# Attention scores by pairs of heads against their own 64 keys, and weighted values as alternating row halves

## The chip, the cores and the metric

One core of one Trainium2 chip runs the whole program. The metric is device time in microseconds for one execution, lower is better. The engines are PE (TensorE, matrix products; its weight loads are listed as PEld), DVE (VectorE), ACT (ScalarE), POOL (GpSimd) and SP (SyncE, which here only issues DMAs).

## What is computed

A gated cross-attention block followed by a gated mixture-of-experts block, for 64 sequences of 64 tokens with 256 channels. The change touches only the attention part. With 16 query heads, 4 key/value heads (each serves 4 query heads) and a head size of 128:

```python
q = (layernorm(x) @ Wq + bq)   # [64 seq, 64 tok, 16 heads, 128]
k = (ctx @ Wk + bk)            # [64 seq, 64 keys, 4 heads, 128]
v = (ctx @ Wv + bv)
k = repeat(k, 4); v = repeat(v, 4)
q = rmsnorm(q) * qn_w;  k = rmsnorm(k) * kn_w
scores = einsum('bhsd,bhed->bhse', q, k) / sqrt(128) + mask
probs = softmax(scores)
out = einsum('bhse,bhed->bhsd', probs, v) @ Wo
x = x + tanh(g_xattn) * out
...
x = x + tanh(g_ffn) * moe(layernorm(x))
```

Each sequence attends only to its own 64 keys.

## The kernel before

`attention_pass` works on tiles of 128 tokens, which are two sequences b = 0 and 1 of 64 tokens each; there are 32 tiles t. Each engine runs the function `step(k, p, t)` once a tile, in an order written out by hand, and the engines meet only at semaphores. A step of PE is software-pipelined over three tiles:

- `project(t, j)` for j = 0 to 5: keys, four groups of four query heads, values. Each is two contraction halves times three products (high by high, high by low, low by high: every 32-bit number is split into a high and a low part), 128x512, into one of the five PSUM banks of `work`.
- between them the transposes of `xn2` (tile t-2, two instructions, line 799), then `turn_probs(t-1, 0)` and `turn_probs(t-1, 1)` (line 761), the transposes of the probabilities, eight heads each.
- `weighted_values` of tile t-1, in the order g = 0, 1, then the transposes of the next tile's input (line 696) and two 9-column products for the router (line 819), then g = 2, 3. One g is a key/value head with its four query heads.
- the transposes of query and key heads of tile t, `turn_qk(t, j)`, j = 0 to 4 (line 725), between which the output projection of tile t-1, `output_heads(t-1, g)`, takes 12 products of 256 columns for each g. `scores(t, 0)` comes right after `turn_qk(t, 4)`, then `output_heads(t-1, 3)`, then `scores(t, 1)`. The u in `scores(t, u)` is a half of the heads (8 of 16).

In `scores`, the stationary operand is one head's 128 tokens (both sequences) and the moving operand all 128 keys of the tile, so half of each 128x128 result, the products of one sequence's tokens with the other's keys, is never read. DVE takes the two useful blocks in `take_scores` (line 563, two instructions of 64 partitions), and finds the maxima (`largest_scores`). POOL subtracts them (`shift`), ACT takes exponents, DVE sums and inverts (`sums`, whose last instruction writes `row_inv`), POOL normalises (`normalise_probs`, line 338).

After its transposition a pair of heads lies in the partitions as even head in rows 0 to 63 and odd head in rows 64 to 127. The values of sequence b lie in rows 64b to 64b+63 of `v_own`. So half of the products need the values of a sequence in the other rows. SP copies them there by two DMAs a tile, `v_other<-v_own`, after POOL has written the low part of the values (`v_split`), and PE waits for the copy (`v_swapped`).

After the weighted values ACT copies each bank into `ot_h` (line 469) and DVE writes the remainder into `ot_l` (line 652). `output_heads(t-1, g)` waits until g+1 of these four remainders are there (`o_split`).

Other lines that are named below: DVE adds the bias to each projection (`add_bias`, 544), writes `xn2` (617), `qt_l` (531) and `kt_l` (656); ACT takes squares for the root mean square (`squares`, 405) and writes `pt_h` (413), the high part of the transposed probabilities; POOL computes and applies the norm (`rms_norm`, 349 and 354). DVE's line 669 adds the attention's result to x once a tile and so marks the tiles.

After the attention pass `ffn_pass` follows, which the change leaves alone.

Of the kernel before, what the change touches and what calls it, by code (L numbers as in the profile page):

```python
# [17 lines left out]
F32 = mybir.dt.float32  # L18
# [9 lines left out]
P = 128  # L28
# [38 lines left out]
def attention_pass(nc, ins, kept, scratch):  # L67
# [10 lines left out]
    with ExitStack() as es:  # L78
# [36 lines left out]
        v_other = sb("v_other", [P, 2, 2, KVF], F32R)  # L115
        qt_h, qt_l = sb("qt_h", [P, NH, P], F16), sb("qt_l", [P, NH, P], F16)
# [44 lines left out]
        v_swapped = [sem(f"v_swapped{i}") for i in range(2)]  # L161
# [5 lines left out]
        pv_done, o_high, o_split = sem("pv_done"), sem("o_high"), sem("o_split")  # L167
# [66 lines left out]
        def _(sp):  # L234
# [34 lines left out]
            def step(k, p, t):  # L269
# [118 lines left out]
        def _(act):  # L388
# [21 lines left out]
            def probs_high(t, u):  # L410
                act.wait_ge(p_turned, t * 2 + (u - 1))
                wait_for(act, pv_done, t * 4 - 4)
                act.activation(pt_h[:, u, :, :], turn[:, 1 - u, :].rearrange("p (i n) -> p i n", i=GQ),
                               ACT.Copy).then_inc(p_high, 1)
# [12 lines left out]
            def step(k, p, t):  # L427
# [31 lines left out]
                for g in range(NKV):  # L459
                    if g == 2 and has(t, 1):  # L460
                        x_highs(t + 1)
                    if g == 2 and has(t, -2):
                        act.wait_ge(lg_done, t - 1)
                        act.activation(logits[:, bass.ds(t - 2, 1), :], yb[:, 0:NE + 1].unsqueeze(1), ACT.Copy
                                       ).then_inc(lg_taken, 1)
                    if has(t, -1):
                        act.wait_ge(pv_done, t * 4 + (g - 3))
                        wait_for(act, y_done, t - 1)
                        act.activation(ot_h[:, GQ * g:GQ * g + GQ, :],
                                       work[:, g, :].rearrange("p (i n) -> p i n", i=GQ),  # L470
                                       ACT.Copy).then_inc(o_high, 1)
                if isinstance(t, int) and t == 0:
                    act.wait_ge(w_step, 9)
                if has(t, 0):
# [5 lines left out]
                    wait_for(act, pv_done, t * 4 - 4)  # L480
                    act.activation(v_own[:, p, 0, :], v32[:, :], ACT.Copy).then_inc(v_high, 1)
                    for j in range(4):
                        if j == 1:
                            act.wait_ge(rn_ready, t * 5 + (ACT_NORM + 1))
                            for h in range(GQ):
# [6 lines left out]
                        act.activation(qt_h[:, 4 * j:4 * j + 4, :],  # L492
                                       turn[:, 1 - j % 2, :].rearrange("p (h n) -> p h n", h=4),
# [8 lines left out]
        def _(dve):  # L502
# [26 lines left out]
            def q_low(t, j):  # L529
                dve.wait_ge(qk_high, t * 5 + (j + 2))  # L530
                dve.tensor_tensor(qt_l[:, 4 * j:4 * j + 4, :],  # L531
                                  turn[:, 1 - j % 2, :].rearrange("p (h n) -> p h n", h=4),
                                  qt_h[:, 4 * j:4 * j + 4, :], ALU.subtract).then_inc(qk_split, 1)
# [21 lines left out]
            def take_scores(t, u):  # L555

                heads = slice(u * Q8, u * Q8 + Q8)
                pair = work[:, 2 * u:2 * u + 2, :].rearrange("p b (i n) -> p (b i) n", i=GQ)
                dve.wait_ge(s_done, t * 2 + (u + 1))
                wait_for(dve, p_turned, t * 2)  # L560
                for b in range(2):
                    rows, own = slice(b * SEQ, b * SEQ + SEQ), slice(b * SEQ, b * SEQ + SEQ)
                    dve.scalar_tensor_tensor(  # L563
                        probs[rows, heads, :], pair[rows, :, own], w_small[rows, 6:7],
                        mask[rows, :].unsqueeze(1).broadcast_to([SEQ, Q8, SEQ]), ALU.mult, ALU.add
                    ).then_inc(s_taken, 1)

            def largest_scores(t, u):
                heads = slice(u * Q8, u * Q8 + Q8)
                dve.wait_ge(s_taken, t * 4 + (2 * u + 2))  # L570
# [36 lines left out]
            def step(k, p, t):  # L607
# [38 lines left out]
                for g in range(NKV):  # L646
                    if g == 2 and has(t, 1):
                        x_lows(t + 1)
                    if has(t, -1):
                        heads = slice(GQ * g, GQ * g + GQ)  # L650
                        dve.wait_ge(o_high, t * 4 + (g - 3))
                        dve.tensor_tensor(ot_l[:, heads, :], work[:, g, :].rearrange("p (i n) -> p i n", i=GQ),
                                          ot_h[:, heads, :], ALU.subtract).then_inc(o_split, 1)
# [35 lines left out]
        def _(pe):  # L689
# [9 lines left out]
            def project(t, j):  # L699
# [38 lines left out]
            def weighted_values(p, g):  # L738


                u, slot = g // 2, g % 2
                rows = slice(slot * SEQ, slot * SEQ + SEQ)
                bank = work[:, g, :].rearrange("p (i n) -> p i n", i=GQ)
                for b in range(2):
                    v = v_own if b == slot else v_other
                    cols = slice(b * SEQ, b * SEQ + SEQ)
                    ins_ = three_products(
                        pe, bank[:, :, cols], v[rows, p, 0, g * HD:(g + 1) * HD], v[rows, p, 1, g * HD:(g + 1) * HD],
                        pt_h[rows, u, :, cols], pt_l[rows, u, :, cols], True, True)
                ins_.then_inc(pv_done, 1)  # L750
# [13 lines left out]
            def output_heads(t, g):  # L764
# [3 lines left out]
                pe.wait_ge(o_split, t * 4 + (g + 1))  # L768
# [19 lines left out]
            def step(k, p, t):  # L788
# [20 lines left out]
                if has(t, -1):  # L809
                    pe.wait_ge(v_swapped[pp], pk * 32 + 32)  # L810
                for g in range(NKV):
                    if g == 2 and has(t, 1):
# [3 lines left out]
                    if g == 2 and has(t, -2):  # L816
# [5 lines left out]
                    if has(t, -1):  # L822
                        if g % 2 == 0:
                            pe.wait_ge(p_split, t * 2 + (g // 2 - 1))
                        if has(t, 0):
                            pe.wait_ge(proj_taken, t * 6 + (g + 2))
                        elif g == 0:
                            pe.wait_ge(s_taken, t * 4)
                        weighted_values(pp, g)
# [858 lines left out]
```

## Time and profile before

| what | value |
|---|---|
| time, median of 3 runs | 1266.86 us (1266.26 to 1268.35) |
| span of the profiled execution, first to last instruction | 1264.7 us |
| PE busy, whole span | 1174.9 us (93%) |
| PE weight loads busy | 1045.7 us (83%) |
| DVE busy | 875.3 us (69%) |
| ACT busy | 685.9 us (54%) |
| POOL busy | 685.4 us (54%) |
| mean granted TensorE clock | 0.971 of 2.4 GHz |

The profile gives the profiled execution's span and no other time of its own; the median of the three runs lies 2.2 us above that span. A record of a matrix product covers its whole passage through the array, and the next one starts before it ends, so the distance between two starts, not the length of a record, is what one product takes. In rows that end in xN, N records are merged, and the length is that of all of them together.

### The profile page before, as it was taken

The numbers are of one execution on the slowest core, as the hardware profiler recorded it, in microseconds if no ns is written. First come the engines' busy times: TensorE is split into PE (matmuls) and PEld (weight loads), VectorE is DVE, ScalarE is ACT, GpSimd is POOL, SyncE is SP. The second block draws the span as 40 slices with busy tenths as digits, with TensorE's granted clock in tenths as the row PEclk, the third lists the DMA queues.
The fourth block names the chain that finished last, engine by engine and source line by source line (L and its number), as shares of the span: only waits on it lengthen the run. The fifth ranks groups of instructions, "written<-read, shape, count | busy, mean of one in ns | idle before, by whom it ended". The sixth has DMA issues, their size and how long they took to land. (4 is left out here: it accounts for less than half of the span.)

```text
span 1264.7 us, 28486 instructions
## 1 busy us (share of the span) xinstructions
PE 1174.9 (93%) x8650; PEld 1045.7 (83%) x8651; DVE 875.3 (69%) x1749; ACT 685.9 (54%) x2423; POOL 685.4 (54%) x881
## 2 busy tenths in 40 slices
PE   4899999999999999999999999859999999999993
PEld 3698898888889888888888988748878889898883
DVE  5778878888887887888788788536544444444474
ACT  5656765765676576577567657322333355555220
POOL 4566776776676677667667766420676000000775
PEclk9799999999999999999999999769999999999996
DMA  7122223213212311321322231163576433333375
GB/s 260 40 72 80 56 62 103 55 55 92 73 55 71 94 55 55 104 61 55 82 83 55 57 100 48 51 195 125 188 229 215 138 117 115 115 107 109 98 248 188
DMA packets 109279, 131.54 MB, mean 104 GB/s; under 512 B 11177, under 2 KB 92466, under 8 KB 108850
## 3 DMA queue, kind: packets, MB, share of 16 engines
q1 hardware_dynamic: 94194, 103.62, 27.8%
q0 software_dynamic: 6144, 16.79, 4.0%
q10 hardware_dynamic: 8896, 10.55, 2.7%
q8 instruction: 25, 0.41, 0.1%
q14 instruction: 20, 0.16, 0.0%
HBM read 63.29 MB, written 50.86 MB: 90 GB/s over the span
## 5 line engine op out<-in xcount | busy, mean ns | idle before, releaser
L405 ACT ACTIVATE sq_junk<-qk 128x128 bf16<-128x128 f32 x640 | 188.5, 298 | 89.6 <-DVE qk L544 89.4
L1161 POOL DMA_INDIRECT ex_all<-sorted_y,slot x64 | 67.7, 1058 | 209.3 <-DMA sorted_y<-raw_p 190.1
L349 POOL TENSOR_TENSOR rnorm<-meansq,neg_half 128x4 f32<-128x4 f32 x160 | 161.7, 1011 | 12.5
L62 PE MATMUL yb<-wo_h,ot_h 128*128 128x256 f32 x512 | 155.3, 303 | 0.0
L331 POOL TENSOR_TENSOR probs<-probs,row_max 128x512 f32<-128x512 f32 x64 | 69.0, 1077 | 151.4 <-DVE row_max L571 151.4
L531 DVE TENSOR_TENSOR qt_l<-turn,qt_h 128x512 f16<-128x512 f32 x128 | 85.6, 689 | 90.5 <-ACT qt_h L492 90.3
L64 PE MATMUL yb<-wo_h,ot_l 128*128 128x256 f32 x512 | 145.1, 283 | 0.0
L63 PE MATMUL yb<-wo_l,ot_h 128*128 128x256 f32 x512 | 144.5, 282 | 0.0
L354 POOL TENSOR_TENSOR qk<-qk,rnorm 128x512 f32<-128x512 f32 x128 | 133.5, 1043 | 10.1
L405 ACT ACTIVATION_READ_ACCUMULATOR sq_junk<-qk 128x1 f32 x640 | 121.4, 190 | 0.0
L544 DVE TENSOR_TENSOR qk<-work,bias 128x512 f32<-128x512 f32 x160 | 106.1, 680 | 19.3 <-PE work L64 18.3
L419 ACT ACTIVATE probs<-probs 128x512 f32<-128x512 f32 x64 | 40.0, 625 | 133.3 <-POOL probs L331 133.3
L62 PE MATMUL work<-wq_h,xc_h 128*128 128x512 f32 x256 | 104.9, 410 | 1.5 <-DVE wq_l L507 1.5
L492 ACT ACTIVATE qt_h<-turn 128x512 f16<-128x512 f32 x128 | 73.1, 596 | 61.2 <-PE turn L725 58.5
L1153 POOL DMA_INDIRECT sorted_x<-xrow,slot x64 | 64.3, 1004 | 69.6 <-DVE slot L1358 46.4
L63 PE MATMUL work<-wq_l,xc_h 128*128 128x512 f32 x256 | 101.9, 398 | 0.0
L64 PE MATMUL work<-wq_h,xc_l 128*128 128x512 f32 x256 | 101.8, 398 | 0.0
L338 POOL TENSOR_TENSOR probs<-probs,row_inv 128x512 f32<-128x512 f32 x64 | 66.9, 1046 | 60.4 <-DVE row_inv L553 60.4
L63 PEld LDWEIGHTS yb<-wo_l,ot_h 128*128 128x128 f32 x512 | 98.3, 192 | 0.0
L725 PE MATMUL turn<-ident,qk 128*128 128x128 f32 x640 | 93.9, 278 | 4.5 <-DVE xc_l L526 3.4
L563 DVE SCALAR_TENSOR_TENSOR probs<-work,w_small,mask 64x512 f32<-64x512 f32 x128 | 95.7, 747 | 3.3 <-PE work L64 1.2
L62 PEld LDWEIGHTS yb<-wo_h,ot_h 128*128 128x128 f32 x512 | 97.8, 191 | 0.2 <-issue 0.2
(218 smaller groups left out, 3830.2 us busy)
## 6 DMA issues: line engine op xcount, KB each, us to landing
v_other<-v_own SPq DMA_DIRECT2D x64, 256.0 KB, 3.7
sorted_x<-zeros SPq DMA_DIRECT2D x32, 288.0 KB, 3.0
raw_p<-sorted_x SPq DMA_DIRECT2D x36, 256.0 KB, 2.7
sorted_y<-raw_p SPq DMA_DIRECT2D x36, 256.0 KB, 2.2
xt<-in_x_dram SPq DMA_DIRECT2D x32, 128.0 KB, 2.1
ct<-in_ctx_dram SPq DMA_DIRECT2D x32, 128.0 KB, 2.2
xr<-in_x_dram SPq DMA_DIRECT2D x32, 128.0 KB, 2.8
x_scratch<-x SPq DMA_DIRECT2D x32, 128.0 KB, 3.1
```

What stands on the lines that cost most here:

```text
L62: eng.matmul(out, stat_hi, mov_hi, start=first, stop=False)
L63: eng.matmul(out, stat_hi, mov_lo, start=False, stop=False)
L64: return eng.matmul(out, stat_lo, mov_hi, start=False, stop=last)
L331: pool.tensor_tensor(probs[:, heads, :], probs[:, heads, :], row_max[:, heads].unsqueeze(2).broadcast_to([P, Q8, SEQ]), ALU.subtract).then ...
L349: pool.tensor_tensor(rnorm[:, s], meansq[:, s], neg_half[:, s], ALU.pow).then_inc(rn_ready, 1)
L354: pool.tensor_tensor(part, part, rnorm[:, s].unsqueeze(2).broadcast_to([P, 4, HD]), ALU.mult).then_inc(normed, 1)
L405: ins_ = act.activation(sq_junk[:, col:col + HD], qk[:, col:col + HD], ACT.Square, scale=1.0 / QK_GAIN, accum_out=sumsq[:, 4 * j + h:4 * j ...
L492: act.activation(qt_h[:, 4 * j:4 * j + 4, :], turn[:, 1 - j % 2, :].rearrange("p (h n) -> p h n", h=4), ACT.Copy).then_inc(qk_high, 1)
L531: dve.tensor_tensor(qt_l[:, 4 * j:4 * j + 4, :], turn[:, 1 - j % 2, :].rearrange("p (h n) -> p h n", h=4), qt_h[:, 4 * j:4 * j + 4, :], AL ...
L544: dve.tensor_tensor(dst, work[:, bank_of[j], :], bias[:, col:col + BANK], ALU.add).then_inc(proj_taken, 1)
L563: dve.scalar_tensor_tensor(probs[rows, heads, :], pair[rows, :, own], w_small[rows, 6:7], mask[rows, :].unsqueeze(1).broadcast_to([SEQ, Q8 ...
L725: ins_ = pe.transpose(turn[:, bank, i * P:i * P + P], qk[:, col + i * HD:col + (i + 1) * HD], ident[:, :])
```

## The change

`scores` now makes one product for a pair of heads and one sequence: the stationary operand is two heads of 64 tokens (128 columns), the moving operand the 64 keys of that sequence. `qt_h` and `qt_l` are laid out as sequence, head, token for that. The result has the even head's tokens in rows 0 to 63 and the odd head's in rows 64 to 127, and all of it is read: `take_scores` is one instruction of 128 partitions. The scores of a half u fill one bank (2 + u) where they filled two. The blocks of `probs` are in the order pair, sequence, so that after the transposition the partitions are the two sequences' keys, the same rows in which `v_own` has their values. `v_other`, its DMAs and the semaphore `v_swapped` are gone. `weighted_values(p, u)` alternates between rows 0 to 63 (b = 0, bank 2u) and rows 64 to 127 (b = 1, bank 2u + 1). Both banks of a half u are finished together, and `output_heads(t-1, g)` waits for two remainders with g = 0 and 1 and for four with g = 2 and 3.

```diff
@@ tiles, semaphores
-        v_other = sb("v_other", [P, 2, 2, KVF], F32R)
-        qt_h, qt_l = sb("qt_h", [P, NH, P], F16), sb("qt_l", [P, NH, P], F16)
+        qt_h, qt_l = sb("qt_h", [P, 2, NH, SEQ], F16), sb("qt_l", [P, 2, NH, SEQ], F16)
@@ SP
-                    wait_for(sp, v_split, t + 1)
-                    wait_for(sp, pv_done, t * 4 - 4)
-                    half = P // 2
-                    sp.dma_start(v_other[0:half, p, :, :].bitcast(F32), v_own[half:P, p, :, :].bitcast(F32)).then_inc(v_swapped[p], 16)
-                    sp.dma_start(v_other[half:P, p, :, :].bitcast(F32), v_own[0:half, p, :, :].bitcast(F32)).then_inc(v_swapped[p], 16)
@@ ACT
                     if has(t, -1):
-                        act.wait_ge(pv_done, t * 4 + (g - 3))
-                        wait_for(act, y_done, t - 1)
-                        act.activation(ot_h[:, GQ * g:GQ * g + GQ, :],
-                                       work[:, g, :].rearrange("p (i n) -> p i n", i=GQ),
-                                       ACT.Copy).then_inc(o_high, 1)
+                        for b in range(2):
+                            act.wait_ge(pv_done[b], t * 2 + (u - 1))
+                            wait_for(act, y_done, t - 1)
+                            act.activation(ot_h[:, u * Q8:u * Q8 + Q8, b * SEQ:b * SEQ + SEQ],
+                                           work[:, 2 * u + b, :].rearrange("p (i n) -> p i n", i=Q8),
+                                           ACT.Copy).then_inc(o_high, 1)
@@ DVE, take_scores
-                for b in range(2):
-                    rows, own = slice(b * SEQ, b * SEQ + SEQ), slice(b * SEQ, b * SEQ + SEQ)
-                    dve.scalar_tensor_tensor(
-                        probs[rows, heads, :], pair[rows, :, own], w_small[rows, 6:7],
-                        mask[rows, :].unsqueeze(1).broadcast_to([SEQ, Q8, SEQ]), ALU.mult, ALU.add
-                    ).then_inc(s_taken, 1)
+                dve.scalar_tensor_tensor(
+                    probs[:, heads, :], work[:, 2 + u, :].rearrange("p (i n) -> p i n", i=Q8), w_small[:, 6:7],
+                    mask[:, :].unsqueeze(1).broadcast_to([P, Q8, SEQ]), ALU.mult, ALU.add
+                ).then_inc(s_taken, 1)
@@ PE, project
-                if j == 1:
-                    wait_for(pe, s_taken, t * 4 - 2)
                 if j == 3:
-                    wait_for(pe, s_taken, t * 4)
+                    wait_for(pe, s_taken, t * 2 - 1)
+                if j == 4:
+                    wait_for(pe, s_taken, t * 2)
@@ PE, scores
-                for place in range(Q8):
-                    g, i = 2 * u + place % 2, place // 2
-                    h, at_ = g * GQ + i, (place % 4) * P
-                    ins_ = three_products(pe, work[:, 2 * u + place // 4, at_:at_ + P], qt_h[:, h, :], qt_l[:, h, :],
-                                          kt_h[:, g, :], kt_l[:, g, :], True, True)
+                for pair in range(GQ):
+                    h = u * Q8 + 2 * pair
+                    g = h // GQ
+                    for b in range(2):
+                        own = slice(b * SEQ, b * SEQ + SEQ)
+                        at_ = (2 * pair + b) * SEQ
+                        ins_ = three_products(pe, work[:, 2 + u, at_:at_ + SEQ],
+                                              qt_h[:, b, h:h + 2, :], qt_l[:, b, h:h + 2, :],
+                                              kt_h[:, g, own], kt_l[:, g, own], True, True)
@@ PE, weighted_values
+                for half in range(2):
+                    g = 2 * u + half
+                    pairs = slice(2 * half, 2 * half + 2)
+                    dims = slice(g * HD, (g + 1) * HD)
+                    products = ((0, pt_h), (0, pt_l), (1, pt_h))
+                    for n, (low, pt) in enumerate(products):
+                        for b in range(2):
+                            rows = slice(b * SEQ, b * SEQ + SEQ)
+                            ins_ = pe.matmul(work[:, 2 * u + b, half * 2 * P:(half + 1) * 2 * P],
+                                             v_own[rows, p, low, dims], pt[rows, u, pairs, :],
+                                             start=n == 0, stop=n == 2)
+                            if half == 1 and n == 2:
+                                ins_.then_inc(pv_done[b], 1)
@@ PE, output_heads
-                pe.wait_ge(o_split, t * 4 + (g + 1))
+                pe.wait_ge(o_split, t * 4 + (2 * (g // 2) + 2))
@@ PE, step
-                    pe.wait_ge(v_swapped[pp], pk * 32 + 32)
+                    pe.wait_ge(v_split, t)
```

The first place is on PE, the weighted values of the first half of the heads in the tile loop, before the change. Each line is one instruction (its weight load is not listed).

```order
L761 MATMUL turn<-ident,probs 128x128 x3
L62 MATMUL work<-pt_h,v_own 128x4x64 [waits proj_taken,p_split,v_swapped0]
L63 MATMUL work<-pt_l,v_own 128x4x64
L64 MATMUL work<-pt_h,v_own 128x4x64
L62 MATMUL work<-pt_h,v_other 128x4x64
L63 MATMUL work<-pt_l,v_other 128x4x64
L64 MATMUL work<-pt_h,v_other 128x4x64
L62 MATMUL work<-pt_h,v_other 128x4x64 [waits proj_taken]
L63 MATMUL work<-pt_l,v_other 128x4x64
L64 MATMUL work<-pt_h,v_other 128x4x64
```

The same place of the changed kernel:

```order
L764 MATMUL turn<-ident,probs 128x128 x3
L749 MATMUL work<-pt_h,v_own 128x256 [waits proj_taken,p_split,v_split]
L749 MATMUL work<-pt_h,v_own 128x256
L749 MATMUL work<-pt_l,v_own 128x256 x2
L749 MATMUL work<-pt_h,v_own 128x256 x4
L749 MATMUL work<-pt_l,v_own 128x256 x2
L749 MATMUL work<-pt_h,v_own 128x256 x2
```

There are twelve instructions in both (before, three more of `v_own` follow the nine shown). Before, six instructions of one row half come ahead of six of the other; now each line's neighbours are of different row halves, and the wait in the middle has gone to the head.

The second place is on DVE, from the scores of the first half of the heads to those of the second, before the change:

```order
L563 SCALAR_TENSOR_TENSOR probs<-work,w_small,mask 64x512 [waits p_turned,s_done]
L563 SCALAR_TENSOR_TENSOR probs<-work,w_small,mask 64x512
L570 REGISTER_ALU
L571 TENSOR_REDUCE row_max<-probs 128x8 [waits s_taken]
L667 ISA [waits y_done]
L57 REGISTER_ALU [waits xr_in1]
L669 SCALAR_TENSOR_TENSOR x1<-yb,tanh_g,xr 128x256 [waits x1_out1]
```

And of the changed kernel:

```order
L557 SCALAR_TENSOR_TENSOR probs<-work,w_small,mask 128x512 [waits p_turned,s_done]
L565 TENSOR_REDUCE row_max<-probs 128x8 [waits s_taken]
L664 ISA [waits y_done]
L57 REGISTER_ALU [waits xr_in1]
L666 SCALAR_TENSOR_TENSOR x1<-yb,tanh_g,xr 128x256 [waits x1_out1]
```

One instruction stands where two stood, and what follows it is the same.

## Rows read from the trace of the kernel before

**Rows 1.** Busy time by engine in one tile: PE, PEld, DVE, ACT, POOL, clock, DMA share, GB/s.

```profile
400.00:424.47 24.47, 23.98 (x195) 21.41 (x195) 20.09 (x38) 15.84 (x63) 16.87 (x24) 1.00 0.26 71
```

**Rows 2.** DVE's line 669 in order of time, first and 31st tile: start, length.

```profile
69.34 0.48 DVE L669 SCALAR_TENSOR_TENSOR x<-yb,tanh_g,xr 128x256 f32<-128x256 f32 x1
...
802.38 0.48 DVE L669 SCALAR_TENSOR_TENSOR x<-yb,tanh_g,xr 128x256 f32<-128x256 f32 x1
```

**Rows 3.** PE in order of time, one tile: start, length, idle before and its releaser.

```profile
406.71 1.03 PE L725 MATMUL turn<-ident,qk 128*128 128x128 f32 x8
407.58 0.22 PE L62 MATMUL work<-kt_h,qt_h 128*128 128x128 f16 x1
...
408.87 0.22 PE L64 MATMUL work<-kt_h,qt_l 128*128 128x128 f16 x1
...
415.78 0.40 PE L64 MATMUL work<-wq_h,xc_l 128*128 128x512 f32 x1
416.67 0.44 PE L799 MATMUL yb<-ident,xn 128*128 128x128 f32 x2 [0.49 <-DVE xn L617]
...
419.73 0.60 PE L761 MATMUL turn<-ident,probs 128*128 128x128 f32 x4
...
422.10 0.38 PE L62 MATMUL work<-pt_h,v_own 64*128 64x256 f32 x1
...
422.45 0.39 PE L62 MATMUL work<-pt_h,v_other 64*128 64x256 f32 x2
...
423.14 0.27 PE L64 MATMUL work<-pt_h,v_own 64*128 64x256 f32 x1
...
423.84 0.51 PE L819 MATMUL yb<-gate_t,x2t 128*128 128x9 f32 x4
...
425.94 0.36 PE L62 MATMUL yb<-wo_h,ot_h 128*128 128x256 f32 x1
```

**Rows 4.** DVE in order of time, the same tile, same columns.

```profile
407.98 1.29 DVE L531 TENSOR_TENSOR qt_l<-turn,qt_h 128x512 f16<-128x512 f32 x2 [1.18 <-ACT qt_h L492]
409.18 1.52 DVE L563 SCALAR_TENSOR_TENSOR probs<-work,w_small,mask 64x512 f32<-64x512 f32 x2
...
415.00 1.29 DVE L544 TENSOR_TENSOR qk<-work,bias 128x512 f32<-128x512 f32 x2
416.21 0.41 DVE L617 TENSOR_SCALAR xn<-x,moments,rstd 128x256 f32<-128x256 f32 x1
...
424.49 1.29 DVE L652 TENSOR_TENSOR ot_l<-work,ot_h 128x512 fp32r<-128x512 f32 x2
```

**Rows 5.** ACT in order of time, the same tile, same columns.

```profile
415.81 0.31 ACT L405 ACTIVATE sq_junk<-qk 128x128 bf16<-128x128 f32 x1 [2.60 <-DVE qk L544]
...
420.45 0.60 ACT L413 ACTIVATE pt_h<-turn 128x512 fp32r<-128x512 f32 x1
...
423.87 1.06 ACT L469 ACTIVATE ot_h<-work 128x512 fp32r<-128x512 f32 x2
```

**Rows 6.** POOL in order of time, the same tile, same columns.

```profile
405.27 1.04 POOL L354 TENSOR_TENSOR qk<-qk,rnorm 128x512 f32<-128x512 f32 x1
...
419.04 1.04 POOL L338 TENSOR_TENSOR probs<-probs,row_inv 128x512 f32<-128x512 f32 x1 [0.38 <-DVE row_inv L553]
```

**Rows 7.** Groups by line and shape on DVE: busy us, mean ns, idle before.

```profile
L563 DVE SCALAR_TENSOR_TENSOR probs<-work,w_small,mask 64x512 f32<-64x512 f32 x128 | 95.7, 747 | 3.3 <-PE work L64 1.2
...
L656 DVE SCALAR_TENSOR_TENSOR kt_l<-turn,w_small,kt_h 128x512 f16<-128x512 f32 x32 | 23.7, 741 | 0.0
```

**Rows 8.** Groups by line and shape, weight loads of 32-bit and f16 operands.

```profile
L63 PEld LDWEIGHTS yb<-wo_l,ot_h 128*128 128x128 f32 x512 | 98.3, 192 | 0.0
...
L63 PEld LDWEIGHTS work<-kt_l,qt_h 128*128 128x128 f16 x512 | 50.7, 99 | 0.4
```

**Rows 9.** Weight loads in order of time, in the weighted values.

```profile
422.44 0.19 PEld L62 LDWEIGHTS work<-pt_h,v_other 64*128 64x128 f32 x2
```

**Rows 10.** DMA issues by line, KB each, us from issue to landing.

```profile
v_other<-v_own SPq DMA_DIRECT2D x64, 256.0 KB, 3.7
```

More of the change, by code:

```diff
@@ L166, in attention_pass @@
         p_turned, p_high, p_split = sem("p_turned"), sem("p_high"), sem("p_split")
-        pv_done, o_high, o_split = sem("pv_done"), sem("o_high"), sem("o_split")
+        pv_done = [sem(f"pv_done{b}") for b in range(2)]
+        o_high, o_split = sem("o_high"), sem("o_split")
         y_done, x1_ready = sem("y_done"), sem("x1_ready")
@@ L458, in step @@
                     act.activation(tanh_g[:, :], kept["gates"][:, :], ACT.Tanh).then_inc(gates_done, 1)
-                for g in range(NKV):
-                    if g == 2 and has(t, 1):
+                for u in range(2):
+                    if u == 1 and has(t, 1):
                         x_highs(t + 1)
-                    if g == 2 and has(t, -2):
+                    if u == 1 and has(t, -2):
                         act.wait_ge(lg_done, t - 1)
@@ L645, in step @@
                     x_statistics(k + 1, p, t + 2)
-                for g in range(NKV):
-                    if g == 2 and has(t, 1):
+                for u in range(2):
+                    if u == 1 and has(t, 1):
                         x_lows(t + 1)
                     if has(t, -1):
[L650 to L653, printed above, removed]
+                        heads = slice(u * Q8, u * Q8 + Q8)
+                        for b in range(2):
+                            own = slice(b * SEQ, b * SEQ + SEQ)
+                            dve.wait_ge(o_high, t * 4 + (2 * u + b - 3))
+                            dve.tensor_tensor(ot_l[:, heads, own],
+                                              work[:, 2 * u + b, :].rearrange("p (i n) -> p i n", i=Q8),
+                                              ot_h[:, heads, own], ALU.subtract).then_inc(o_split, 1)
                 if has(t, 0):
@@ L729, in scores @@
             def scores(t, u):
-                for place in range(Q8):
-                    g, i = 2 * u + place % 2, place // 2
-                    h, at_ = g * GQ + i, (place % 4) * P
-                    ins_ = three_products(pe, work[:, 2 * u + place // 4, at_:at_ + P], qt_h[:, h, :], qt_l[:, h, :],
-                                          kt_h[:, g, :], kt_l[:, g, :], True, True)
-                ins_.then_inc(s_done, 1)
[L738 to L750, printed above, removed]
+                for pair in range(GQ):
+                    h = u * Q8 + 2 * pair
+                    g = h // GQ
+                    for b in range(2):
+                        own = slice(b * SEQ, b * SEQ + SEQ)
+                        at_ = (2 * pair + b) * SEQ
+                        ins_ = three_products(pe, work[:, 2 + u, at_:at_ + SEQ],
+                                              qt_h[:, b, h:h + 2, :], qt_l[:, b, h:h + 2, :],
+                                              kt_h[:, g, own], kt_l[:, g, own], True, True)
@@ new lines, in scores, with weighted_values @@
+                ins_.then_inc(s_done, 1)
+            def weighted_values(p, u):
+                for half in range(2):
[4 more added lines that the diff above has]
+                    for n, (low, pt) in enumerate(products):
+                        for b in range(2):
+                            rows = slice(b * SEQ, b * SEQ + SEQ)
[4 more added lines that the diff above has]
+                                ins_.then_inc(pv_done[b], 1)
@@ L809, in step @@
                 if has(t, -1):
-                    pe.wait_ge(v_swapped[pp], pk * 32 + 32)
-                for g in range(NKV):
-                    if g == 2 and has(t, 1):
+                    pe.wait_ge(v_split, t)
+                for u in range(2):
+                    if u == 1 and has(t, 1):
                         if not has(t, -1):
@@ L815, in step @@
                         turn_tile(np_, t + 1)
-                    if g == 2 and has(t, -2):
+                    if u == 1 and has(t, -2):
                         pe.wait_ge(x2_split, t - 1)
```

29 lines of the change are left out of this document (13 added, 16 removed).

## Prediction, before the changed kernel had run

> **What bounds the kernel now.** The busy shares come first. In one tile of 24.47 us PE is busy 23.98 us, DVE 20.09, POOL 16.87, ACT 15.84, at the full clock [rows 1]. The tiles repeat: from the first to the 31st line 669 there are (802.38 - 69.34) / 30 = 24.43 us a tile [rows 2]. So about 30 equal periods carry the change, and the question is what sets one period.
>
> PE in order of time shows it nearly without gaps, with one real wait [rows 3]. The last product of the third projection starts at 415.78, and the transposes of `xn2` at 416.67. From 416.67 to 419.73 there are two transposes (0.2 us) and 12 products of 512 columns, so one takes (3.06 - 0.2) / 12 = 0.24 us. PE was free at 416.02 and lost 0.65 us waiting for DVE. DVE's rows say why [rows 4]: from the scores at 409.18 to `xn2` at 416.21 it has no idle time long enough to be printed, and `xn2` stands behind two score takes and two bias additions. PE and DVE are therefore both close to the bound, and I read the chains through them.
>
> Four chains close on themselves once a tile:
>
> - **PE alone**: its work plus the 0.65 us.
> - **Chain A, POOL and DVE**: `turn_qk(t, 4)` on PE at 407.14 (four transposes into the row of eight at 406.71 [rows 3]), `qt_l`, the DVE sequence from 409.18, `row_inv`, then POOL from 419.04 without a gap until the last norm one tile on (405.27 + 1.04 = 406.31 [rows 6]), then `turn_qk(t, 4)`. Slack: 407.14 - 406.31 = 0.83 us.
> - **Chain B, DVE, ACT, PE**: the same DVE sequence to the first bias addition at 415.00 [rows 4], ACT's squares from 415.81 and from there ACT without a gap to `ot_h` at 423.87 [rows 5], DVE's first two `ot_l`, which end at 424.49 + 1.29 = 425.78 [rows 4], PE's first `output_heads` at 425.94 [rows 3], and PE to the next `turn_qk(t, 4)`.
> - **Chain C, PE and ACT**: PE's probability transposes end at 419.73 + 0.60 = 420.33 [rows 3], ACT's `pt_h` starts at 420.45 and ACT runs on to `ot_h` at 423.87 [rows 5], `ot_l` ends at 425.78, then PE from `output_heads` through the scores and the projections to the next probability transposes.
>
> A hand-over costs about 0.05 us: `xn2` ends at 416.62, PE starts at 416.67 [rows 3, 4]. So B has 425.94 - 425.78 - 0.05 = 0.11 us of slack at PE's door, if PE needs both remainders, and C has 420.45 - 420.33 - 0.05 = 0.07 us more at ACT's.
>
> **The change, part by part.**
>
> *Score take on DVE.* Two instructions of 64 partitions last 1.52 us together [rows 4], 747 ns each [rows 7]. One of 128 partitions and 512 elements is put at the 741 ns of the like instruction on 128 partitions [rows 7]. It saves 0.77 us, twice a tile: 1.54 us, all in the DVE sequence on which chains A and B and the `xn2` wait rest. DVE then reaches `xn2` at about 414.7, before PE wants it, so the 0.65 us go.
>
> *Scores on PE.* 48 products a tile. Now one takes (408.87 - 407.58) / 23 = 56 ns [rows 3], with 128 moving columns. Afterwards 64 columns move, under as many weight loads of 128 columns. The floor is half of it, 28 ns; if the weight load sets the pace, it is 56 ns still. An f16 weight load's record is 99 ns, a 32-bit one's 192 [rows 8]: shorter by more than the 56 ns in which a pair now fits, so the load in f16 probably is not the limit at 56, but nothing here shows it alone. I take 40 ns, near the middle. The gain, called S, is 48 x 15.5 = 0.74 us (0 to 1.34).
>
> *Weighted values.* 12 products of 256 columns for each half u, half of 0.24 us each, would take 11 x 0.12 = 1.32 us from first to last start. Measured: 423.14 - 422.10 = 1.04 us [rows 3]. The row at 422.45 is two products in 0.39 us, where a single one lasts 0.38, and their weight loads also come two at once, in 0.19 us [rows 9]. The products of the first row half's end and the second's beginning ran together: three pairs (lines 62, 63 and 64 of g = 0 and g = 1), nine steps for twelve. In full alternation there are six steps: 3 x 0.12 x 2 = 0.71 us a tile off PE (0 if it fails). The Trainium skill has the same in "TensorEngine Tiling (Array Packing)", Key Properties: different tiles of the array can run weight loads and products in parallel. Its section Gotcha 1 adds that row tiles must not share a PSUM bank at the same time; the two halves here write to banks 2u and 2u + 1.
>
> *Waits.* `output_heads(t-1, 0)` now needs two remainders instead of one; before, the second was ready 0.16 us ahead of it, so nothing shows yet. But PE will come earlier by 0.65 + S + 0.71 us and will stand there. That is where the stall goes: from `xn2` to the first `output_heads`. Behind it in PE's queue are all the query transposes, and so chains B and C.
>
> *The copy of the values.* It lands 3.7 us after issue [rows 10]. POOL's last norm ends at 406.31, the low part of the values follows it, and PE wants them at 422.10: some ten microseconds of cover. It costs nothing now and its removal gives nothing. SP no longer stands at it, which lets stores and loads start earlier; nobody waits for those. *Layouts*: `qt_h`, `qt_l`, `ot_h`, `ot_l` are written in runs of 64 elements with the same element counts; I take the same durations.
>
> **The sum.** Savings for a period, each chain by itself, with 0.10 us taken off where PE restarts after a wait:
>
> - PE alone: 0.65 + 0.71 + S = 1.36 + S
> - A: 1.54 + 0.83 - 0.05 = 2.32
> - B: 1.54 + 0.11 - 0.10 = 1.55
> - C: 0.65 + S + 0.07 + 0.11 - 0.10 = 0.73 + S
>
> The smallest counts. With S = 0.74 it is C, 1.47 us, just ahead of B. Thirty periods give 44 us; the first tile and the drain after the last, which have the score takes on their path too, some 2 us more (an estimate: 1.5 us of DVE and part of the weighted values). The profiled span of 1264.7 becomes 1218.7; with the 2.2 us between that span and the median, 1220.9. I predict **1221 us**. The weighted values' 0.71 us are in no chain but PE's own and are forecast to give nothing.
>
> **The rivals.**
>
> *R1: short scores are no faster.* The pace stays at 56 ns because the weight load sets it. S = 0, C gives 0.73 x 30 + 2 = 24 us: 1243 us. For it: 128 weight columns a product are unchanged. Against it: rows 8 as read above. The Trainium skill, "TensorE: Matmul & The Clock Gate", section LDWEIGHTS and the one on weight-path modes, speaks for this rival: 128 columns take 107 ns and the fast load is measured as about twice as fast, 53 ns, by which S would be 0.1 and the time some 1240 us. The row of 56 ns rules out the 107 but not the 53. Chance 0.20.
>
> *R2: the new order of row halves does not pair.* PE alone then gives 0.65 + S = 1.39 at S = 0.74: 1223 us, hardly to be told from the forecast. With R1 together it is 0.65, 1245 us. I count it within the forecast and within R1.
>
> *R3: ACT and DVE catch up, so that only chain A binds.* If what looks like an unbroken ACT run (423.87 - 415.81) had slack inside, 2.2 us a period could be had: 1264.7 + 2.2 - 2.2 x 30 - 3 = 1198 us. For it: ACT is busy only 15.84 us. Against: within those 8 us no ACT idle is printed. Chance 0.06.
>
> *R4, slower: short products expose the weight load.* The four 9-column products of 32 bits in 0.51 us [rows 3], less 0.22 for the last record, are 97 ns apart: a short product cost more than a long one's 56. If 64-column f16 products went at 97 ns, S = -1.99, chain C would be 1.26 us longer a tile: about 1303 us. It decides from 0.73 + S < 0, that is above 56 + 15 = 71 ns a score product. Against: those are 32-bit, whose loads are twice as long. Chance 0.05.
>
> The forecast, C or B at the bound with score products of 28 to 50 ns (1218 to 1235 us), has 0.67. Other mishaps, 0.02.
>
> **How the numbers follow.** The likeliest is 1221; from 28 ns (B: 48 us, 1218) to R1 at 1243, with 3 us on either side for hand-overs that I have taken as 0.05 to 0.10, the range is 1210 to 1246, which leaves out R3, R4 and little else. A change of 0.2% (2.5 us) is about what a measurement of this kernel tells from none. Faster: forecast, R1 and R3, 0.93; same 0.02; slower 0.05.
>
> **What would show it.** Right: score products about 40 ns apart; L749's records in pairs, 0.7 us from first to last start; one score take of 0.74 us; no wait at the `xn2` transposes; a new wait of PE at the first `output_heads` of about 0.5 us; 22.96 us a tile. Wrong: score products at 56 ns or above 71, an `xn2` wait that remains, or DVE's layout writes longer than 689 ns.

## Result: 1204.38 us, a ratio of 0.9526

The changed kernel takes 1204.38 us (median of 4 runs, 1202.71 to 1209.64) against 1266.56 us before (4 runs). The ratio on record is 0.9526, with a 95% interval from 0.9506 to 0.9546; the quotient of the two medians would be 0.951. The direction was forecast, the size was not: 62 us were gained by the medians (60 by the ratio) instead of 46, and 1204 lies below the range of 1210 to 1246 us.

The profiled span fell from 1264.7 to 1201.0 us, by 63.7 us. The first lines of the changed kernel's page (busy us, share of the span, instructions):

```profile
span 1201.0 us, 28120 instructions
PE 1115.0 (93%) x8650; PEld 983.5 (82%) x8651; DVE 821.0 (68%) x1685; ACT 685.7 (57%) x2423; POOL 682.6 (57%) x881
```

DVE lost 64 instructions (64 score takes) and 54 us, PE 60 us with as many instructions as before. To see where the time went, the first and the 31st tile are compared. DVE in order of time, changed kernel (start, length):

```profile
64.97 0.47 DVE L666 SCALAR_TENSOR_TENSOR x<-yb,tanh_g,xr 128x256 f32<-128x256 f32 x1
...
742.82 0.47 DVE L666 SCALAR_TENSOR_TENSOR x<-yb,tanh_g,xr 128x256 f32<-128x256 f32 x1
762.17 0.48 DVE L666 SCALAR_TENSOR_TENSOR x<-yb,tanh_g,xr 128x256 f32<-128x256 f32 x1 [5.46 <-PE yb L64]
```

A period is now (742.82 - 64.97) / 30 = 22.60 us, where it was 24.43 [rows 2]: 1.84 us less, 55.2 us in 30 periods. The first mark comes 4.4 us earlier (69.34 against 64.97). The rest of the 63.7, 4.1 us, falls after the 31st mark.

PE in order of time, one tile of the changed kernel, answers to [rows 3]:

```profile
399.95 1.04 PE L722 MATMUL turn<-ident,qk 128*128 128x128 f32 x8
400.82 0.19 PE L62 MATMUL work<-kt_h,qt_h 128*128 128x64 f16 x1
...
401.49 0.19 PE L64 MATMUL work<-kt_h,qt_l 128*128 128x64 f16 x1
...
407.79 0.40 PE L64 MATMUL work<-wq_h,xc_l 128*128 128x512 f32 x1
408.10 0.44 PE L802 MATMUL yb<-ident,xn 128*128 128x128 f32 x2
...
411.16 0.60 PE L764 MATMUL turn<-ident,probs 128*128 128x128 f32 x4
...
412.99 0.60 PE L764 MATMUL turn<-ident,probs 128*128 128x128 f32 x4
413.52 0.39 PE L749 MATMUL work<-pt_h,v_own 64*128 64x256 f32 x2
413.74 0.28 PE L749 MATMUL work<-pt_l,v_own 64*128 64x256 f32 x2
413.86 0.40 PE L749 MATMUL work<-pt_h,v_own 64*128 64x256 f32 x4
414.10 0.28 PE L749 MATMUL work<-pt_l,v_own 64*128 64x256 f32 x2
414.21 0.28 PE L749 MATMUL work<-pt_h,v_own 64*128 64x256 f32 x2
...
416.26 0.66 PE L722 MATMUL turn<-ident,qk 128*128 128x128 f32 x4
417.34 0.36 PE L62 MATMUL yb<-wo_h,ot_h 128*128 128x256 f32 x1 [0.43 <-DVE ot_l L648]
...
422.58 1.04 PE L722 MATMUL turn<-ident,qk 128*128 128x128 f32 x8
```

Four things are to be read here. The score products are (401.49 - 400.82) / 23 = 29 ns apart, where they were 56. The weighted values come in pairs, 0.69 us from the first to the last start against 1.04. The wait ahead of the `xn2` transposes has shrunk from 0.65 us to some 0.08: they start 0.31 us after the product before them, where 0.23 us is the distance without a wait (e3 below), and 0.06 us after `xn2` is written (407.64 + 0.40 in DVE's rows below). And the wait has moved to the first `output_heads`: the four query transposes from 416.26 are through after 4 x 0.11 us, so PE could start at about 416.7 and starts at 417.34.

DVE, ACT and POOL in the same tile, which answer to [rows 4], [rows 5] and [rows 6]:

```profile
401.21 1.29 DVE L528 TENSOR_TENSOR qt_l<-turn,qt_h 128x512 f16<-128x512 f32 x2 [1.18 <-ACT qt_h L489]
402.42 0.74 DVE L557 SCALAR_TENSOR_TENSOR probs<-work,w_small,mask 128x512 f32<-128x512 f32 x1
403.20 0.69 DVE L565 TENSOR_REDUCE row_max<-probs 128x8 f32<-128x512 f32 x1
403.80 0.47 DVE L666 SCALAR_TENSOR_TENSOR x<-yb,tanh_g,xr 128x256 f32<-128x256 f32 x1
...
405.84 0.69 DVE L565 TENSOR_REDUCE row_max<-probs 128x8 f32<-128x512 f32 x1
406.44 1.28 DVE L541 TENSOR_TENSOR qk<-work,bias 128x512 f32<-128x512 f32 x2
407.64 0.40 DVE L611 TENSOR_SCALAR xn<-x,moments,rstd 128x256 f32<-128x256 f32 x1
...
415.90 1.29 DVE L648 TENSOR_TENSOR ot_l<-work,ot_h 128x512 fp32r<-128x512 f32 x2 [0.22 <-ACT ot_h L465]
```

```profile
407.24 0.31 ACT L399 ACTIVATE sq_junk<-qk 128x128 bf16<-128x128 f32 x1 [1.56 <-DVE qk L541]
...
411.93 0.60 ACT L408 ACTIVATE pt_h<-turn 128x512 fp32r<-128x512 f32 x1
...
413.62 0.60 ACT L408 ACTIVATE pt_h<-turn 128x512 fp32r<-128x512 f32 x1
...
415.29 1.06 ACT L465 ACTIVATE ot_h<-work 128x512 fp32r<-128x512 f32 x2
```

```profile
421.14 1.04 POOL L348 TENSOR_TENSOR qk<-qk,rnorm 128x512 f32<-128x512 f32 x1
```

Chain B can now be walked once round, link by link, in both kernels (us; `turn_qk(t, 4)` is the second half of the row of eight transposes, 0.43 us behind its start):

| link | before | after |
|---|---|---|
| `turn_qk(t, 4)` to first score take | 407.14 to 409.18: 2.04 | 400.38 to 402.42: 2.04 |
| score take to bias addition | 409.18 to 415.00: 5.82 | 402.42 to 406.44: 4.02 |
| bias addition to ACT's squares | 0.81 | 0.80 |
| squares to `ot_h` | 415.81 to 423.87: 8.06 | 407.24 to 415.29: 8.05 |
| `ot_h` to end of second `ot_l` | 423.87 to 425.78: 1.91 | 415.29 to 417.19: 1.90 |
| to the first `output_heads` | 0.16 | 0.15 |
| `output_heads` to `turn_qk(t, 4)` | 425.94 to 431.61: 5.67 | 417.34 to 423.01: 5.67 |

(431.61 is 407.14 and one tile of 24.47 us.) One link changed, DVE's sequence around the two score takes, by 1.80 us. All others kept their lengths to 0.01 us. POOL's last norm ends at 421.14 + 1.04 = 422.18, again 0.83 us ahead of the `turn_qk(t, 4)` at 423.01, so chain A does not bind.

The chain that binds begins and ends as B was named: DVE's sequence, ACT up to `ot_h`, `ot_l`, PE. It lost more than was forecast. In its middle the rows show a way round that the table hides. ACT's second `pt_h` of a tile starts 0.03 us after PE's transposes for it have ended (412.99 + 0.60 = 413.59), and it was 0.04 us before the change:

```profile
421.57 0.60 PE L761 MATMUL turn<-ident,probs 128*128 128x128 f32 x4
```

```profile
422.21 0.60 ACT L413 ACTIVATE pt_h<-turn 128x512 fp32r<-128x512 f32 x1
```

These transposes start 4.89 us after those of `xn2` (4.90 before), and `xn2` stands behind the same DVE sequence as the bias addition. So the wait that ends last in ACT's run is one for PE, by way of `xn2`. ACT's squares alone would have been through some 0.15 us sooner in both kernels: its two `pt_h` start 0.20 and 0.12 us after the instruction before them (0.15 and 0.19 before the change), where neighbouring instructions start 0.09 to 0.10 us apart. In the changed kernel PE by its own work, chain C, would have been 0.08 us sooner. There the three ways lie within 0.15 us of each other. No run moves one of the first two alone, so this order is read from the rows and not tested; DVE's 1.80 us stand in both of them.

### The profile page after: what moved, and what is told of

The parts are those of the page before. It is cut to its first block and busy times, and to the rows that moved or that the text cites. A ratio compares the mean times of both kernels' runs of the same rounds, so it can differ in the third digit from the quotient of the medians.

```text
span 1201.0 us, 28120 instructions
## 1 busy us (share of the span) xinstructions
PE 1115.0 (93%) x8650; PEld 983.5 (82%) x8651; DVE 821.0 (68%) x1685; ACT 685.7 (57%) x2423; POOL 682.6 (57%) x881
## 5 line engine op out<-in xcount | busy, mean ns | idle before, releaser
L64 PEld LDWEIGHTS yb<-wo_h,ot_l 128*128 128x128 f32 x512 | 97.0, 189 | 0.0
```

What stands on the lines that cost most here:

```text
L64: return eng.matmul(out, stat_lo, mov_hi, start=False, stop=last)
```

## Experiments

Periods are (31st mark - first mark) / 30, as above. The ratios are to runs of the kernel before taken beside each kernel: its median was 1265.20 us beside e1 to e4 and 1264.42 us beside e5 to e8.

| kernel | median us | ratio to before, 95% | period us |
|---|---|---|---|
| before | 1266.56 | 1 | 24.43 |
| changed | 1204.38 | 0.9526 (0.9506 to 0.9546) | 22.60 |
| e1, two takes of 64 partitions | 1261.66 | 0.9983 (0.9970 to 0.9996) | 24.39 |
| e2, row halves in turn | 1207.60 | 0.9551 (0.9533 to 0.9568) | 22.66 |
| e3, wide score products | 1239.77 | 0.9805 (0.9786 to 0.9824) | 23.68 |
| e4, counted by two | 1205.21 | 0.9539 (0.9518 to 0.9560) | 22.64 |
| e5, two takes by heads | 1213.15 | 0.9586 (0.9565 to 0.9608) | 22.84 |
| e6, remainders first | 1187.64 | 0.9393 (0.9375 to 0.9412) | 22.02 |
| e7, e6 and row halves in turn | 1206.75 | 0.9543 (0.9522 to 0.9565) | 22.65 |
| e8, squares later | 1195.66 | 0.9458 (0.9439 to 0.9478) | 22.30 |

**e1: the score take in two instructions again.** Theory D is the prediction's: DVE's sequence sets the period, through ACT and PE.

```diff
-                dve.scalar_tensor_tensor(
-                    probs[:, heads, :], work[:, 2 + u, :]...
+                for b in range(2):
+                    rows = slice(b * SEQ, b * SEQ + SEQ)
+                    dve.scalar_tensor_tensor(
+                        probs[rows, heads, :], work[rows, 2 + u, :]...
```

> The changed kernel, with the score take of each half made by two instructions of 64 partitions again (same bank, same result). Theory D (DVE's sequence between the last qt_l and the first bias addition sets the period, by chain B): the tile of 22.63 us grows by 2 x 0.77 = 1.54 us, or by 1.80 us if the 0.12 us that vanished behind each row_max come back too; 30 tiles and the first one give 1252 to 1262 us. Rival P (the gain came from PE's shorter work, DVE's two instructions lie beside it): under 0.3 us a tile, 1204 to 1213 us.

Measured: 1261.66 us, nearly the time of before, with all of PE's shorter work in place: by the ratio 2 us are gained, by the period 0.05 us a tile. Undoing this one edit of DVE costs 57 us. DVE and PE in order of time, e1:

```profile
406.35 1.52 DVE L559 SCALAR_TENSOR_TENSOR probs<-work,w_small,mask 64x512 f32<-64x512 f32 x2
407.90 0.69 DVE L568 TENSOR_REDUCE row_max<-probs 128x8 f32<-128x512 f32 x1
408.62 0.48 DVE L669 SCALAR_TENSOR_TENSOR x<-yb,tanh_g,xr 128x256 f32<-128x256 f32 x1
```

```profile
413.82 0.44 PE L805 MATMUL yb<-ident,xn 128*128 128x128 f32 x2 [1.63 <-DVE xn L614]
...
422.99 0.39 PE L62 MATMUL yb<-wo_h,ot_h 128*128 128x256 f32 x1 [0.34 <-DVE ot_l L651]
```

PE waits 1.63 us for `xn2` and 0.34 us for `ot_l`: what its work became shorter by is spent standing. The distance from `row_max` to the next instruction is back at 0.72 us (407.90 to 408.62), against 0.60 in the changed kernel. D holds, with the 1.80 us, by either way from DVE to `ot_h`; P is out.

**e2: row halves in turn.**

```diff
-                for half in range(2):
-                    for n, (low, pt) in enumerate(products):
-                        for b in range(2):
+                for b in range(2):
+                    for half in range(2):
+                        for n, (low, pt) in enumerate(products):
```

> The changed kernel, with the weighted values in the order of before: six products of rows 0 to 63, then six of rows 64 to 127, instead of alternating. Theory D: PE comes 0.7 us a tile later to the first output_heads, where it stands 0.67 us too early now, so the period grows by 0.0 to 0.1 us and the time by 0 to 3 us (1204 to 1207 us), and PE's wait there is gone. Rival P (PE's own work sets the period): 0.71 us a tile, 21 us, 1225 us.

Measured: 1207.6 us, 0.06 us a tile more. The intervals of the two ratios overlap, so the 3 us between the medians are hardly told from none. PE in order of time, e2:

```profile
415.12 0.38 PE L749 MATMUL work<-pt_h,v_own 64*128 64x256 f32 x1
...
416.16 0.27 PE L749 MATMUL work<-pt_h,v_own 64*128 64x256 f32 x1
...
418.95 0.36 PE L62 MATMUL yb<-wo_h,ot_h 128*128 128x256 f32 x1
```

The twelve products take 1.04 us again and PE's wait at the first `output_heads` is gone. The alternation does what it says to PE, and in the changed kernel it is worth almost nothing.

**e3: score products of 128 columns.**

```diff
-                        at_ = (2 * pair + b) * SEQ
-                        ins_ = three_products(pe, work[:, 2 + u, at_:at_ + SEQ], ...
-                                              kt_h[:, g, own], kt_l[:, g, own], True, True)
+                        at_ = 2 * pair * SEQ
+                        ins_ = three_products(pe, work[:, 2 + u, at_:at_ + P], ...
+                                              kt_h[:, g, :], kt_l[:, g, :], True, True)
```

> The changed kernel, with each score product moving all 128 keys of the tile and writing 128 columns (the two sequences' products of a pair write the same columns, so the scores of sequence 0 are replaced: this part of the computation is changed). PE's work is that of before, DVE's that of after. Theory D with chain C (PE's probability transposes, ACT, output_heads, scores, projections): S = 0, the period is 24.47 - 0.65 - 0.18 = 23.64 us, 1.0 us a tile more than now, 1234 to 1237 us. Rival: chain C has more slack than the rows showed, PE alone binds at 23.11 us, 0.48 us a tile more: 1219 us. Second rival: only DVE matters, 1204 us.

This kernel leaves out the scores of sequence 0, which are overwritten, and serves for its time alone. Measured: 1239.77 us and 23.68 us a tile. PE and ACT in order of time, e3:

```profile
403.21 0.40 PE L64 MATMUL work<-wq_h,xc_l 128*128 128x512 f32 x1
403.44 0.38 PE L801 MATMUL yb<-ident,xn 128*128 128x128 f32 x2
```

```profile
407.22 0.60 ACT L408 ACTIVATE pt_h<-turn 128x512 fp32r<-128x512 f32 x1 [0.80 <-PE turn L763]
```

PE does not wait for `xn2` (0.23 us from start to start), and ACT stands 0.80 us for PE's transposes. The period is chain C's 23.64, as foreseen; the time is 3 to 6 us over the expectation; 1.6 of them lie ahead of the first mark, which comes at 66.54 instead of 64.97. So chain C is real: with the scores as wide as before, DVE's part and the row halves would have gained 25 us by the ratio. Together with e1 this is nearly a square, in us a tile: neither part 24.43, PE's part alone 24.39, DVE's part alone 23.68, both 22.60 (the last three have the new order of row halves, the first has not). The gains do not add, since each chain needs its own link shortened.

**e4: a register instruction ahead of `row_max`.**

```diff
-                ).then_inc(s_taken, 1)
+                ).then_inc(s_taken, 2)
-                dve.wait_ge(s_taken, t * 2 + (u + 1))
+                dve.wait_ge(s_taken, t * 4 + (2 * u + 2))
```

> The changed kernel, with the semaphore of the score take counted by two, so that the wait of row_max needs a register of its own again, as before (the order of instructions then has one register instruction more ahead of each row_max). It asks where the 0.12 us behind each row_max went. If the register instruction makes them: 0.24 us a tile more, 1211 us, and the distance from row_max to the next instruction is 0.72 us. If it is the two 64-partition instructions that make them (then e1 shows them): 1204 us and 0.60 us.

Measured: 1205.21 us, and 0.60 us from `row_max` to the next instruction. The register instruction, which e1 and e5 have too, costs nothing that can be told from the scatter (22.64 us a tile against 22.60).

**e5: two takes of 128 partitions, by heads.**

```diff
+                for half in range(2):
+                    some = slice(u * Q8 + half * GQ, u * Q8 + half * GQ + GQ)
+                    dve.scalar_tensor_tensor(
+                        probs[:, some, :],
+                        work[:, 2 + u, half * 2 * P:(half + 1) * 2 * P]...
```

> The changed kernel, with the score take of each half made by two instructions again, but each of 128 partitions and 256 elements (four heads) instead of 64 partitions and 512. If it is the halves of the partitions that keep neighbouring instructions from overlapping: the two here overlap, row_max stays 0.60 us ahead of the next instruction, and a tile grows only by the second instruction's fixed part, 0.1 to 0.2 us twice: 1208 to 1218 us. If it is merely that there are two instructions whose completion row_max waits for: 0.72 us behind row_max, and 0.5 us a tile or more: 1220 us or more.

Measured: 1213.15 us. DVE in order of time, e5:

```profile
405.65 0.87 DVE L559 SCALAR_TENSOR_TENSOR probs<-work,w_small,mask 128x256 f32<-128x256 f32 x2
406.56 0.69 DVE L568 TENSOR_REDUCE row_max<-probs 128x8 f32<-128x512 f32 x1
407.16 0.48 DVE L669 SCALAR_TENSOR_TENSOR x<-yb,tanh_g,xr 128x256 f32<-128x256 f32 x1
```

Two instructions of half the elements cost 0.87 us, 0.13 more than the one of 0.74, and the distance behind `row_max` stays 0.60: twice 0.13 is the 0.25 us a tile by which the period grew. The extra 0.12 us behind `row_max` thus appear only with the two 64-partition instructions (before and e1). What causes them is open: the trace has no record between `row_max` and the instruction behind it.

**e6: the faster version.** Chain B has work in it that PE's first `output_heads` doesn't need: ACT's last four squares and DVE's input statistics.

```diff
-                if has(t, 0):
+                if has(t, 0) and not has(t, -1):
                     squares(t, 4)
...
                                        ).then_inc(lg_taken, 1)
+                    if u == 1 and has(t, 0) and has(t, -1):
+                        squares(t, 4)
...
-                if has(t, 2):
+                if has(t, 2) and not has(t, -1):
                     x_statistics(k + 1, p, t + 2)
                 for u in range(2):
+                    if u == 1 and has(t, 2) and has(t, -1):
+                        x_statistics(k + 1, p, t + 2)
```

> The changed kernel, with two pieces of work moved out of chain B behind the first pair of ot_h and ot_l: ACT's last four squares of a tile (behind the router's logits) and DVE's statistics of the input two tiles on. Theory D: the first output_heads is ready 0.67 us or more earlier, PE no longer waits there and PE's own work becomes the period, 22.63 - 0.67 = 21.96 us; 30 tiles make 20 us: 1184 us, with 1182 to 1190 for what the moved squares delay. Rival: ACT's squares come too late for POOL and the query transposes, chain A or a new wait takes the gain: 1200 us or more.

Measured: 1187.64 us, 0.9393 of before, the fastest of all. Busy time of e6 in one period (PE, PEld, DVE, ACT, POOL, clock, DMA share, GB/s), and of the changed kernel:

```profile
400.00:421.97 21.97, 21.97 (x196) 19.51 (x195) 18.18 (x37) 15.74 (x63) 16.78 (x24) 1.00 0.18 55
```

```profile
400.00:422.63 22.63, 22.20 (x196) 19.53 (x195) 18.25 (x37) 15.81 (x62) 17.10 (x24) 1.00 0.17 54
```

PE is now busy without a break and is the bound, at 22.02 us a tile where 21.96 were worked out.

**e7: e6 with the row halves in turn.** The edit is e2's, on e6.

> The kernel of e6, with the weighted values in the order of before (six products of rows 0 to 63, then six of rows 64 to 127). With PE as the bound the alternation is worth its 0.71 us a tile: 21 us more than e6, 1205 us. Rival: e6 is bound by another chain, and this one gives e6's time within 5 us.

Measured: 1206.75 us, 0.63 us a tile and 19 us more than e6. The alternation that was worth at most some 3 us in the changed kernel is worth 19 once PE is the bound (0.63 of the 0.71 us expected). The reverse holds too: e7 and e2 differ by e6's edits and take 22.65 and 22.66 us a tile, so without the alternation the two moved pieces give nothing.

**e8: the squares alone.** The edit is the part of e6's on ACT.

> The changed kernel, with ACT's four squares alone moved, DVE's order untouched. DVE is free 0.21 us before the first ot_l starts now, so chain B shortens by 0.21 us at most: 6 us, 1198 us. If the squares were all of chain B, it would give as much as e6.

Measured: 1195.66 us, 0.30 us a tile instead of 0.21 at most: somewhat more than half of e6's gain, so ACT and DVE share chain B's last stretch. DVE in order of time, e8, shows where the 0.09 us that the expectation lacked come from: `ot_l` starts before the statistics have ended (410.99 + 0.18), and the expectation had counted to their end.

```profile
410.99 0.18 DVE L515 BATCH_NORM_AGGREGATE moments<-stats 128x2 f32<-128x6 f32 x1
411.09 1.29 DVE L650 TENSOR_TENSOR ot_l<-work,ot_h 128x512 fp32r<-128x512 f32 x2
```

## The prediction, step by step

Two steps of the sum failed, both by their size: the score take's 1.54 us a tile on DVE, which was 1.80, and the 2 us for the first tile and the drain, which were 8.5. With 1.80 and the measured S, chain B gives 1.81 us a tile and the sum 1210.6 us, the edge of the range; with 8.5 as well it gives 1204.1.

- **The chains**: the period follows the longest, and e1 (DVE's sequence), e3 (C, 23.68 against 23.64 worked out) and e6 (PE alone, 22.02 against 21.96) each bring one of them to the front. In B, "from there ACT without a gap to `ot_h`" missed ACT's waits for PE's transposes, some 0.15 us; since they hang on DVE by `xn2`, the size of B's saving did not suffer.
- **Score take on DVE, "It saves 0.77 us, twice a tile: 1.54 us"**: this is the term that failed most. The take itself lasted what the row said (747 ns in the mean), but DVE's sequence lost 1.80 us, as the instruction behind each `row_max` comes 0.12 us sooner. [rows 4] begin and end that sequence without its inside. DVE of the kernel before, in order of time, would have shown it:

```profile
414.28 0.69 DVE L571 TENSOR_REDUCE row_max<-probs 128x8 f32<-128x512 f32 x1
415.00 1.29 DVE L544 TENSOR_TENSOR qk<-work,bias 128x512 f32<-128x512 f32 x2
```

  Here the next instruction starts after `row_max` has ended (0.72 us), while the two bias additions merged in the second row take 1.29 us for two that last 0.69 each: they overlap. Two such places make 0.24 us a tile, 7 us in all; e1 puts them back. The row shows the distance, but that it would vanish with the second instruction no row before the change could show.
- **S, "I take 40 ns, near the middle"**: measured 29 ns, so S = 48 x (56 - 29) = 1.3 instead of 0.74. That lifted chain C above B; by the forecast's own B (1.55 against 1.47) it is worth 2.4 us.
- **"with 0.10 us taken off where PE restarts after a wait"**: in the tile shown it is so. PE, now waiting, starts 0.15 us after the end of `ot_l`, where the hand-over at `xn2` takes 0.05; before, it started 0.16 us after it without waiting, which was the slack of 0.11 us. The two cancel. In other tiles of the changed kernel the start comes only 0.05 us after the end (at 304.28 and 620.75), so the 0.10 holds in a part of the tiles.
- **Weighted values, 0.71 us off PE and nothing off the time**: right in both halves. Two groups of 0.35 us (1.04 - 0.69), and e2 within 3 us.
- **`xn2` wait gone, new wait at the first `output_heads`**: right, but for the 0.08 us left at `xn2`. The new wait was put at about 0.5 us; in the tile shown it is 0.67 (416.67 to 417.34), and e6 shows 0.58 us a tile to be had there (22.60 - 22.02).
- **The copy of the values** costs nothing either way: no row of it was on a chain before. It wasn't tried by itself.
- **"the first tile and the drain after the last ... some 2 us more"**: failed, it was 8.5 us. The first tile by itself, DVE before and after:

```profile
38.34 1.53 DVE L563 SCALAR_TENSOR_TENSOR probs<-work,w_small,mask 64x512 f32<-64x512 f32 x2 [1.24 <-PE work L64]
...
42.19 0.69 DVE L571 TENSOR_REDUCE row_max<-probs 128x8 f32<-128x512 f32 x1
```

```profile
36.61 0.75 DVE L557 SCALAR_TENSOR_TENSOR probs<-work,w_small,mask 128x512 f32<-128x512 f32 x1
...
38.95 0.69 DVE L565 TENSOR_REDUCE row_max<-probs 128x8 f32<-128x512 f32 x1
```

  There DVE waited 1.24 us for PE's scores, and PE ran them at the lower of its two levels (granted clock 0.50, 1.2 GHz, in the windows 35.50 to 38.60 before and 0.51 in 35.00 to 38.00 after): products 107 ns apart against 53. So PE's part, which later tiles hide, was on the path here. Of the 4.4 us, 0.4 were there before the first score product, 1.3 came by PE up to the first take, 1.5 by the takes up to the second `row_max`, and 1.1 in the next tile up to the mark. After the 31st mark, the last tile gives 2.3 us; the other 1.8 us lie behind it, mostly in the stage that the change leaves alone, and are of the size by which runs of one kernel differ (1202.7 to 1209.6); from the last mark to the end the ten profiles have between 438.5 and 442.1 us.
- **R1, short products no faster**: out, by 29 ns. The Trainium skill, "TensorE: Matmul & The Clock Gate", Weight-path perf modes, gives the fast weight load as measured at about twice the speed; with the time of its section LDWEIGHTS for 128 columns, 107 ns, that makes an estimate of 53 ns. The 29 ns measured here, each with a load of 128 columns, do not agree, and decide. The Trainium skill, "TensorEngine Tiling (Array Packing)", Instruction Overhead, puts some 60 cycles on every product, by which an estimate of the floor is 25 ns at 2.4 GHz; the 29 ns for 64 columns lie just above it.
- **R3** needed much slack inside ACT's run; there were some 0.15 us, but there was work that could stand elsewhere (e6). **R4** is out: 29 ns lie far below its 71.

The sum by terms: 44 us for 30 periods became 55.2 (7.2 from the distances behind `row_max`, 2.4 from S, and 1.6, which is 0.05 us a tile, from what is left), and 2 became 8.5.

## What to carry to other kernels

When several engines are close to the bound, write down each chain that closes on itself in one iteration and take the smallest saving among them: a part that shortens only the busiest engine (e1: 0.05 us a tile of 1.84) can be worth almost nothing until another chain moves, and then all of its worth (19 us for the row halves between e6 and e7, against some 3 between the changed kernel and e2). Measure a stretch on such a chain from start to start, including the distances between its instructions; a sum of their durations missed 0.26 of 1.80 us. Where several engines are busy side by side, look too for waits too short to be printed: a distance between two starts that is 0.03 to 0.1 us longer than its like marks one. And once the wait has moved, look for work on the new chain that its receiver doesn't need, and put it behind: two pieces of work moved gave another 17 us.

## What the runs showed of the hardware

- An f16 product of 64 columns with its own load of 128 weight columns is issued every 29 ns at the full clock, one of 128 columns every 56 ns, so a load costs at most 29 ns here. Its record lasts 99 ns in both, so the records overlap and their length is not the pace. The 9-column 32-bit products, four in 0.51 us, are far slower than that, and were no guide to f16.
- Products in the two row halves run in pairs when their instructions alternate: the first row of the weighted values holds two in 0.39 us, and four in 0.40 us follow, where a single one lasts 0.38 and 0.28.
- A DVE instruction on 64 partitions lasts as long as one on 128 with the same elements a partition (747 ns both). Two on the two halves of the partitions also start 0.77 us apart (1.52 us for both), without the overlap of 0.09 us a pair that the bias additions show, and the delay of 0.12 us behind the next reduction comes and goes with them (before and e1 against the changed kernel, e4 and e5); its cause is open.
